# Split first weights in three buffers, two blocks ahead, with two stage buffers

## The edit

The split first weights get a third buffer and are split for block n + 2 at place 3 of block n, where before they were split for block n + 1 at place 0 (ScalarE) and 1 (VectorE). The stage buffers of first and second weights go from three to two. A load of first weights is still issued three blocks ahead; one of second weights is issued in block n for block n, where before it was for n + 1. The zero tile that clears the table is halved, so each row is written as two runs of 1 KB.

```diff
-STAGES = 3
+STAGES = 2
+FIRSTS = 3
...
-        zero = sb("zero", [P, ST])
+        zero = sb("zero", [P, ST // 2])
...
-        first = [(sb(f"first{i}H", ...), sb(f"first{i}L", ...)) for i in range(2)]
+        first = [(sb(f"first{i}H", ...), sb(f"first{i}L", ...)) for i in range(FIRSTS)]
...  clear
-                sp.dma_start(table[i][rows, :].rearrange("(p r n) o -> p r (n o)", p=P, n=ST),
-                             zero[:, :].unsqueeze(1).to_broadcast([P, NEXP // CLEARS // P, ST])
+                sp.dma_start(table[i][rows, :].rearrange("(p r n) o -> p r (n o)", p=P, n=ST // 2),
+                             zero[:, :].unsqueeze(1).to_broadcast([P, 2 * NEXP // CLEARS // P, ST // 2])
...  SyncE, ahead of the blocks
-            fill2(0)
             retrieve(0, 0, 0)
+            fill1(STAGES)
...  SyncE, place 0 of block n
-                        fill1(n + STAGES)
-                        fill2(n + 1)
+                        fill1(n + STAGES + 1)
+                        fill2(n)
...  VectorE, block n
-                    elif place_ == 1 and n:
-                        split_first(n + 1)
                     elif place_ == 2 and n:
                         split_second(n - 1)
+                    elif place_ == 3:
+                        split_first(n + 2)
...  ScalarE, split_first
-                    if n > 1:
-                        a.wait_ge(summed, sums_before(n - 1))
-                    a.activation(first[n % 2][0][:, 0:o], ...)
+                    if n >= FIRSTS:
+                        a.wait_ge(summed, sums_before(n - FIRSTS + 1))
+                    a.activation(first[n % FIRSTS][0][:, 0:o], ...)
...  ScalarE, block n
                     if place_ == 0 and n:
                         split_hidden(n - 1)
-                        split_first(n + 1)
                     elif place_ == 1 and n:
                         split_second(n - 1)
                     elif place_ == 2:
                         silu(n)
+                    elif place_ == 3:
+                        split_first(n + 2)
```

More of the change, by code:

```diff
@@ L291, in program @@
         stage2 = [sb(f"stage2_{i}", [P, D]) for i in range(STAGES)]
-        first = [(sb(f"first{i}H", [P, 2 * D], f32r), sb(f"first{i}L", [P, 2 * D], f32r)) for i in range(2)]
+        first = [(sb(f"first{i}H", [P, 2 * D], f32r), sb(f"first{i}L", [P, 2 * D], f32r)) for i in range(FIRSTS)]
         second = [(sb(f"second{i}H", [P, D], f32r), sb(f"second{i}L", [P, D], f32r)) for i in range(2)]
@@ L693, in weigh @@
                 s = sums_before(n) + which
-                wH, wL = first[n % 2]
+                wH, wL = first[n % FIRSTS]
                 if half == 0:
@@ L976, in split_first @@
                     o = 2 * D if ORDER[n][0] == MLP else D
-                    hi, lo = first[n % 2]
+                    hi, lo = first[n % FIRSTS]
                     v.wait_ge(first_high, n + 1)
@@ L1153, in split_first @@
                     a.wait_ge(stage1_in[n % STAGES], 16 * (n // STAGES + 1))
-                    if n > 1:
-                        a.wait_ge(summed, sums_before(n - 1))
-                    a.activation(first[n % 2][0][:, 0:o], stage1[n % STAGES][:, 0:o], ACT.Copy).then_inc(first_high, 1)
+                    if n >= FIRSTS:
+                        a.wait_ge(summed, sums_before(n - FIRSTS + 1))
+                    a.activation(first[n % FIRSTS][0][:, 0:o], stage1[n % STAGES][:, 0:o], ACT.Copy).then_inc(first_high, 1)
             def split_second(n):
```

## What the kernel has to compute

```python
x = x + xattn(layernorm(x), ctx)                       # 16 heads of 32
z = layernorm(x)
q = (z @ Wq).reshape(b, t, 2, H, RET // 2)             # H = 4, RET = 128
sim = einsum('btphn,hkpn->pbthk', q, keys)             # 64 keys a side
# top 8 of each side, top 8 of the 64 sums: scores, idx (of 2048 experts)
w = einsum('btd,bthkd->bthk', z, down_embed[idx])
w = silu(w) * softmax(scores)
experts = einsum('bthk,bthkd->btd', w, up_embed[idx])
mlp = (silu(z @ Wg + bg) * (z @ Wu + bu)) @ Wd + bd    # 512 -> 2048 -> 512
out = x + mlp + experts
```

## Where the time went without the edit

| what | value |
|---|---|
| time, median of 3 runs | 2429.3 us (2425.2 to 2429.77) |
| profiled execution, its own time | 2430.48 us |
| its span | 2429.2 us |
| TensorE busy | 2305.3 us (95%) |
| VectorE busy | 1726.3 us (71%) |
| ScalarE busy | 1089.7 us (45%) |
| GpSimd busy | 1216.4 us (50%) |
| loads of MLP weights, 512 KB and 256 KB, median to landing | 8.1 and 8.4 us |
| loads of expert weights, 256 KB, median to landing | 3.3 us |
| zero writes to the table, 64 of 512 KB, median to landing | 4.8 us |
| granted TensorE clock, mean | 0.988 |

### Profiler output for the unedited kernel

One profiled execution on the slowest core, in us unless ns is written; L12 is line 12 of the kernel. 1 busy time (PEld: TensorE's weight loads), 2 busy tenths in 40 slices (PEclk: granted clock), 3 DMA queues, 4 the chain that ended last, 5 costly groups with the idle time before them and its releaser, 6 DMA issues.

```text
span 2429.2 us, 30345 instructions
## 1 busy us (share of the span) xinstructions
PE 2305.3 (95%) x10216; PEld 1853.0 (76%) x10216; DVE 1726.3 (71%) x3790; ACT 1089.7 (45%) x1635; POOL 1216.4 (50%) x1105
## 2 busy tenths in 40 slices
PE   7789999998999999998999999999999999999999
PEld 5567778777887778777887778877788777877877
DVE  5697757975699656977579676796659966597334
ACT  3334544454444534455344454444534554354333
POOL 2057831776147731776217762277514774157620
PEclk8999999999999999999999999999999999999999
DMA  3644445643476434885258663696437963279833
GB/s 127 223 109 79 68 136 182 102 91 57 156 181 107 86 70 152 168 152 74 76 193 139 94 84 93 190 128 94 79 122 195 118 78 72 83 128 122 100 115 105
DMA packets 160361, 287.09 MB, mean 118 GB/s; under 512 B 49230, under 2 KB 49230, under 8 KB 156750
## 3 DMA queue, kind: packets, MB, share of 16 engines
q1 hardware_dynamic: 127438, 284.56, 55.3%
q0 software_dynamic: 32768, 0.59, 1.1%
HBM read 239.71 MB, written 45.00 MB: 117 GB/s over the span
## 4 chain that ended last, share of the span: by engine, by line
PE 47%; DVE 20%; POOL 19%; issue 10%; ACT 3%; DMA 1%; ACTq 0%; DVEq 0%; POOLq 0%
POOL routing L1268 19%; PE bank L375 15%; PE bank L377 15%; PE bank L376 15%; PE bank L372 2%; DVE first0L L979 1%; DVE first1L L979 1%; DVE den L842 1%; DVE mx L831 1%; DVE gate L998 1%; DVE seen L951 1%; DVE second1L L985 1%; DVE share L947 1%; DVE second0L L985 1%; DVE same L937 1%
## 5 line engine op out<-in xcount | busy, mean ns | idle before, releaser
L1268 POOL DMA_INDIRECT routing<-share,place x1024 | 1115.7, 1090 | 742.6 <-issue 366.8
L375 PE MATMUL bank<-zT,first0H 128*128 128x512 f32 x768 | 309.2, 403 | 28.9 <-DVE first0L L979 15.6
L375 PE MATMUL bank<-zT,first1H 128*128 128x512 f32 x768 | 310.1, 404 | 19.3 <-DVE gate L993 10.6
L377 PE MATMUL bank<-zT,first1L 128*128 128x512 f32 x768 | 303.8, 396 | 0.0
L376 PE MATMUL bank<-zT,first1H 128*128 128x512 f32 x768 | 303.7, 395 | 0.0
L376 PE MATMUL bank<-zT,first0H 128*128 128x512 f32 x768 | 303.7, 395 | 0.0
L377 PE MATMUL bank<-zT,first0L 128*128 128x512 f32 x768 | 303.6, 395 | 0.0
L1179 ACT ACTIVATE hid0H<-gate 128x512 fp32r<-128x512 f32 x128 | 80.8, 631 | 408.6 <-PE bank L377 208.7
L1179 ACT ACTIVATE hid1H<-gate 128x512 fp32r<-128x512 f32 x128 | 80.9, 632 | 346.2 <-PE bank L377 175.9
L1260 POOL TENSOR_TENSOR xt<-xt,bd_row 128x512 f32<-128x512 f32 x32 | 49.4, 1544 | 362.9 <-DVE zn L776 346.1
L375 PE MATMUL bank<-second0H,hid0H 128*128 128x512 f32 x512 | 202.1, 395 | 1.0 <-DVE xt L1009 1.0
(11 more groups left out here) (160 smaller groups left out, 4846.1 us busy)
## 6 DMA issues: line engine op xcount, KB each, us to landing
stage<-in_mlp SPq DMA_DIRECT2D x128, 512.0 KB, 8.1
stage<-in_experts SPq DMA_DIRECT2D x256, 256.0 KB, 3.3
routing<-zero SPq DMA_DIRECT2D x64, 512.0 KB, 4.8
stage<-in_mlp SPq DMA_DIRECT2D x128, 256.0 KB, 8.4
dense<-routing SPq DMA_DIRECT2D x128, 256.0 KB, 3.8
routing<-share,place POOLq DMA_INDIRECT x1024
xt<-in_x SPq DMA_DIRECT2D x32, 256.0 KB, 6.4
plane<-in_wqT SPq DMA_DIRECT2D x8, 1024.0 KB, 7.3
```

What stands on the lines that cost most here:

```text
L375: pe.matmul(o, lH, rH, start=start, stop=False)
L377: return pe.matmul(o, lL, rH, start=False, stop=stop)
L1268: g_.indirect_dma_start(out=table[i], out_offset=bass.IndirectOffsetOnAxis(ap=place[i % 2][:, t, k:k + 1], axis=0), in_=share[i % 2][:, t, ...
```

## A guess before measuring

The prediction took TensorE to bound the kernel, busy 2305.3 of 2429.2 us. It summed 2429.3 - 1.4 (after the last scatter) - 6 (other first-weight waits) + 1 (staging and zero writes) = 2422.9, predicting 2423 us, range 2412 to 2435.

## On the chip

Slower: a run takes 4.5% more time than it did.

The changed kernel takes 2534.1 us (median of 4 runs, 2530.6 to 2544.0) against 2428.3 us for the kernel before beside it: ratio 1.045, 95% interval 1.0431 to 1.0468. It is slower by 105.8 us.

The account below looks back on a forecast made before the run.

Parts of the forecast that it names:

- the one term set against the gains: Two stage buffers and half-length zero writes, where DMA engines are 90% busy, were charged 1 us.
- That nearly all waits for first weights go: At feed-forward block starts, TensorE's 25 waits for first weights' low half, 23.8 us, nearly all go.
- That about half would come back as waits for gate: Of 12.5 us on the path, the wait for gate two places on takes about half; 6 us are left.
- That TensorE's wait of 5.9 us behind the last scatter would shrink by 1.4 us: After the last scatter, VectorE makes first weights' low half right behind gate, which saves 1.4 us.
- That most of TensorE's idle time lies before the first 140 us: Most of TensorE's idle time was placed before 140 us, a stretch the change doesn't touch.
- The rival: In expert blocks second weights land late, some 2 us in each of six tiles, ending at 2436; chance of slower 0.18.
- the smaller packets: In expert blocks, smaller packets were named with thinner staging as making second weights land late, some 2 us per tile.

## Looking back

### Why the prediction was wrong

The forecast was 2423 us, a little faster, and the kernel takes 2534. It reckoned that splitting the first weights two blocks ahead removes TensorE's waits for them, that half of what lies on the path comes back as waits for gate, the tile that TensorE needs from VectorE two places further on, and that thinner staging costs 1 us.

**The cause.** Each block's weights are loaded into a stage buffer, copied to a high half by ScalarE and subtracted to a low half by VectorE, which frees the buffer for the next load. Two parts of the change shorten the lead of a load, the time from its issue to the moment when ScalarE comes for it, and each makes the other worse. With two stage buffers instead of three, a load can start only one block later. And the split of first weights, which VectorE now does two places (steps of a block) later, holds SyncE's loads back, because they wait in order for it. With the split put back to its old places the kernel took 2461.1 us (ratio 1.0125 to the kernel before), with three stage buffers put back 2483.5 us (1.0201), with both 2434.7 us (1.0013, interval 0.9992 to 1.0033). (The last two leave out a bias and the low half of the keys, to make room, 2.5 us of VectorE's work in all.) So the two together are the whole loss of 4.5%, and the later place is the larger part: undone alone, it gives back over two thirds. Two stage buffers alone in the kernel before cost 1.5%. In expert blocks a load of second weights had a lead of 14.8 us, and now has 5.8 us (medians); ScalarE's waits for loaded weights went from 6.8 to 255.5 us, and loads into stage buffers are 9% of the chain that ended last.

The shorter lead is not all that the later place costs. With three stage buffers, the later split kept and the two loads of a block issued in the other order, the leads were nearly as before the change (14.4 us for second weights) and ScalarE waited 33.5 us for loads, and still the kernel took 2459.3 us (1.0128). There VectorE waited 90.3 us for the high halves that ScalarE makes, 6.4 us in the kernel before. With ScalarE's share of the split put back instead, that wait was 0.4 us, and the kernel took 2464.0 us (1.0144). How the cost of the place divides stays open.

**The step that failed** is the one term set against the gains, 1 us for two stage buffers and shorter zero writes, because "most loads land in 8.1 us or less, with over a block of lead". Two stage buffers alone, in the kernel before, cost some 40 us (2471.5 against 2431.1 beside it); with the later place of the split, for which the sum has no term, the loss is 105.8 us. The term was wrong in three ways. The lead was counted in blocks of the program, but ScalarE runs ahead of VectorE, and it is VectorE that releases the load: what the program shows as more than a block was 3.4 us at one wait of the trace (issue at 1928.11, ScalarE there at 1931.5), and the copy started 13.4 us after the issue. The typical landing was used where the longest landings count: with a median lead of 5.8 us and a least one of 2.6 us (before, 14.8 and 7.1), ScalarE waited for 49 of the 128 loads of second expert weights, before for 3. And a late load is paid for more than once, since ScalarE, VectorE and SyncE work in order, so that the next load starts late too.

**That nearly all waits for first weights go** was right: 23.8 us became 5.3, and none were left with staging and place put back. **That about half would come back as waits for gate** was too kind. With staging and place put back, the split two blocks ahead and its third buffer gained nothing (1.0013): gate took 17.1 us more and second weights 10.2, against 23.8 us removed. The reading that fits is that VectorE was late by as much as before, and TensorE met the lateness at the next thing that it needed from it.

**That TensorE's wait of 5.9 us behind the last scatter would shrink by 1.4 us**, because the low half of the first weights comes right behind gate, no run shows. In the changed kernel that order came, but the wait is gone because the tile gets there later than the scatter's weights. With staging and place put back, TensorE waits 5.1 us there, for second weights instead of first ones.

**That most of TensorE's idle time lies before the first 140 us** is a misreading: there it is busy 105.8 of 140.0 us, so 34.2 of the 123.9 us lie there. The sum doesn't use it.

**The rival**, second weights that land late in the expert blocks, named the right direction, but priced it at 2 us in each of six tiles, and left out the place of the split. Its own terms make 2429.3 + 12 = 2441.3 us and not the 2436 that it names. The other half of it, the smaller packets, shows no cost: with zero writes still in runs of 1 KB, and the split two blocks ahead, the kernel came within 0.33% of the one before at the most.

Of the loss, 34.4 us are not waits at all but slower matmuls (2305.3 to 2339.7 us busy). From 1930 to 2220 us TensorE's granted clock was 0.96 after and 1.00 before. The row of that stretch in the kernel after (its length, busy us of TensorE, weight loads, VectorE, ScalarE and GpSimd, then granted clock, DMA share and GB/s):

```profile
1930.00:2220.00 290.00, 262.12 (x1131) 208.96 (x1131) 186.17 (x371) 119.63 (x175) 144.07 (x131) 0.96 0.56 91
```

Within it, after a wait of TensorE of 4.44 us, matmuls started 0.43 us apart for 3 us (granted clock 0.50, that is 1.2 GHz), and then 0.23 apart (1.00, 2.4 GHz). By the Trainium skill, page "TensorE: Matmul & The Clock Gate", section "What's actually happening", "the default state is throttled, and activity releases the throttle"; the trace agrees, with a slow stretch behind the wait. A wait of this size was thus paid twice, once idle and once at half speed.

### What to carry to other kernels

Before a stage buffer is given up, measure the lead of its loads in the trace, from issue to the moment when the consumer comes for it, in the shortest blocks, and hold it against the longest landings and not against the median. Moving a step later in an in-order program also moves every load whose buffer it releases: look at what the loading engine waits for before moving a split. And a wait removed from the busiest engine is worth something only if the engine it waited for has less to do; here VectorE's lateness was met again at gate.

By the Trainium skill, page "Trainium Kernel Development and Optimization", section "Best Practices", one should "Double-buffer for performance". This case's runs differ as to the count: with loads into two stage buffers, everything else as before, the kernel was 1.5% slower than with three.

### What the runs showed that was not expected

The two parts do not add up: undoing the place gives back 3.3 points of the 4.5, undoing the staging 2.5, and there were only 4.5 to give. A ring would explain it, in which a late load makes the split late, and the split the release of the next load: what lengthens it in one place eats the reserve that the other needs. The trace shows the ring at single loads; no run shows that it makes the whole of the excess. Zero writes in runs of 1 KB instead of 2 KB took 5.0 us to land against 4.8 (512 KB each, medians), and no run shows that the kernel paid for it.
